# Changing the order of DMA issues, ScalarE roundings and VectorE steps in a fused state-space and mixture-of-experts layer

## The diff under test

In the setup, the raw load of the shared expert's down weights (`raw_load_0(3)`) is issued in the turn of expert 4 and not of expert 3, that is, behind the weight and mask_up rows of expert 4. At the end of the second shared body ScalarE rounds the routed body's adapter sum (`aw_hi`) and, in batch 0, the piece qb before `exp_abs`, and issues the loads of `rep` last. On VectorE `aw_low` and the low part of qb go behind `add_down` of the body before. In the routed bodies of batch 0 ScalarE rounds qa of the next body before dq of this one, and in the first routed body before `log_w` too, where VectorE also makes its low part before `rest_of_w`, `softplus` and `delta_u`.

```diff
@@ SyncE, setup
                 if e == 1:
                     raw_load_0(0)
                     raw_load_0(1)
-                elif e < 4:
-                    raw_load_0(e)
+                elif e == 2:
+                    raw_load_0(2)
+                elif e == 4:
+                    raw_load_0(3)
@@ ScalarE, shared_1
                 if pre_:
                     dt_evac(b + 1, range(HC))
+                aw_hi(s + 1)
+                if b == 0:
+                    hi("qb", 2)
+                if pre_:
+                    exp_abs(b + 1)
+                if b == 0:
+                    hi("gm2", 2)
+                if pre_:
                     for n in range(NREP):
                         rep_load(b + 1, n)
-                    exp_abs(b + 1)
-                aw_hi(s + 1)
-                if b == 0:
-                    hi("gm2", 2)
-                    hi("qb", 2)
@@ ScalarE, routed
                 h_hi(s, 0)
+                if split_next:
+                    hi("qa", s + 1)
+                if more and e == 0:
+                    log_w(nb)
                 if split_here:
                     hi("dq", s)
-                if more and e == 0:
-                    log_w(nb)
-                if split_next:
-                    hi("qa", s + 1)
@@ VectorE, shared_1
                 aw_first(s + 1)
-                aw_low(s + 1)
-                if b == 0:
-                    lo_piece("qb", 2)
@@ VectorE, routed
                 add_down(s - 1)
+                if e == 0:
+                    aw_low(s)
+                    if b == 0:
+                        lo_piece("qb", s)
@@
                 if split_here:
                     lo_piece("dw", s)
+                if split_here and e == 0:
+                    lo_piece("qa", s + 1)
                 if more and e == 0:
                     rest_of_w(nb)
                     softplus(nb)
@@
                 if split_here:
                     lo_piece("dq", s)
-                if split_next:
+                if split_next and e > 0:
                     lo_piece("qa", s + 1)
```

## The program it belongs to

```python
xs = silu(conv(in_proj_w @ ctx) + conv_b)                 # u, 512 channels x 512 steps
delta = softplus(dt_proj_w @ (x_proj_w @ xs)[:16] + dt_proj_b)
state = state * exp(delta * A) + (delta * u) * B_t        # 16 states per channel, 512 steps
y = sum_n(state * C_t) + D * u
x = x + tanh(g_xattn) * (y * silu(layernorm(x))).T

x1 = layernorm(x)                                         # the experts' input
w = soft weights (8 per expert) of the top 6 of 64 scores
def expert(...):
    xe = x1 + w @ mask_up.T
    gate = silu(fused_linear(xe, gate_W, gate_qa, gate_qb, gate_scale, w))
    up   = fused_linear(xe, up_W, up_qa, up_qb, up_scale, w)
    return fused_linear(gate * up, down_W, down_qa, down_qb, down_scale, w)
x = x + tanh(g_ffn) * (sum_f(expert_f * scalar_f) + shared(x1))
# fused_linear: x @ W.T + scale * (((x @ qa) * w) @ qb)
```

## Baseline

| | |
|---|---|
| time, median of 3 | 1757.23 us |
| the profiled execution's own time | 1758.0 us |
| its span | 1756.2 us |
| PE (matmul) busy | 1596.8 us, 91% |
| DVE (VectorE) busy | 1257.7 us, 72% |
| ACT (ScalarE) busy | 590.0 us, 34% |
| POOL (GpSimd) busy | 809.0 us, 46% |
| bytes moved by DMA | 365.12 MB, mean 208 GB/s |
| setup, 118.52 to 135.50 us | PE busy 16.39 us, DVE 15.73 us of 16.98 us |
| setup, 135.50 to 152.00 us | PE busy 5.81 us, DVE 7.85 us of 16.50 us |
| batch 0, 286.0 to 327.2 us | PE busy 31.09 us, DVE 16.38 us of 41.20 us |
| batch 0, first routed body, 327.2 to 373.4 us | PE busy 39.38 us, DVE 33.11 us of 46.20 us |
| batch 0, second routed body, 373.4 to 420.1 us | PE busy 40.06 us, DVE 46.56 us of 46.70 us |

### Profiler output for the unedited kernel

One profiled execution on the slowest core, in us unless ns is written; L12 is line 12 of the kernel. 1 busy time (PEld: TensorE's weight loads), 2 busy tenths in 40 slices (PEclk: granted clock), 3 DMA queues, 4 the chain that ended last, 5 costly groups with the idle time before them and its releaser, 6 DMA issues.

```text
span 1756.2 us, 19105 instructions
## 1 busy us (share of the span) xinstructions
PE 1596.8 (91%) x6856; PEld 1171.7 (67%) x6856; DVE 1257.7 (72%) x1629; ACT 590.0 (34%) x909; POOL 809.0 (46%) x524
## 2 busy tenths in 40 slices
PE   4686878798978889999999999999999999999999
PEld 2342456566656567767777778777777787777776
DVE  5897847489999995659899866488989744333333
ACT  5532334443344333443243323433343311111111
POOL 2475613189989880118878801078788200000000
PEclk7788989989888999999999999999999999999999
DMA  3354725786768756476766535765677447556652
GB/s 134 128 170 155 267 85 169 254 282 246 273 240 274 261 215 266 159 233 209 259 226 242 208 149 190 246 227 205 209 251 252 150 175 238 187 172 224 220 187 81
DMA packets 109885, 365.12 MB, mean 208 GB/s; under 512 B 20000, under 2 KB 45600, under 8 KB 94048
## 3 DMA queue, kind: packets, MB, share of 16 engines
q1 hardware_dynamic: 100320, 330.09, 53.9%
q10 hardware_dynamic: 9472, 33.82, 5.6%
HBM read 293.62 MB, written 70.25 MB: 207 GB/s over the span
## 4 chain that ended last, share of the span: by engine, by line
PE 59%; DVE 27%; issue 5%; ACT 4%; DMA 3%; POOL 2%; SPq 1%; ACTq 0%; DVEq 0%; POOLq 0%
PE b_g L643 13%; PE b_u L643 13%; DVE ring L1370 6%; DVE ring L1375 4%; PE b_u L736 4%; PE b_q L689 3%; PE b_d L736 3%; PE b_g L736 3%; PE b_q L736 3%; PE b_g L707 2%; DVE tt L1344 2%; PE b_g L674 2%; DVE hhl L1347 2%; DVE xx L1344 2%; PE b_d L626 2%
## 5 line engine op out<-in xcount | busy, mean ns | idle before, releaser
L1267 POOL TENSOR_TENSOR ring<-du,rep 128x512 f32<-128x512 f32 x256 | 391.8, 1535 | 187.9 <-DVE du L1444 116.2
L643 PE MATMUL b_g<-xnb,gm 128*128 128x512 f32 (+1 forms) x1440 | 358.8, 398 | 2.1 <-DVE xnb L1347 1.5
L643 PE MATMUL b_u<-xnb,gm 128*128 128x512 f32 (+1 forms) x1440 | 352.1, 393 | 7.5 <-DVE xx L1344 7.5
L1276 POOL TENSOR_TENSOR yx<-yx,ring 128x512 f32<-128x512 f32 x192 | 283.9, 1479 | 102.7 <-DVE ring L1375 102.7
L1370 DVE TENSOR_TENSOR_SCAN ring<-b_a,ring 128x512 f32<-128x512 f32 x256 | 309.8, 1210 | 22.2 <-POOL ring L1267 14.1
L643 PEld LDWEIGHTS b_g<-xnb,gm 128*128 128x128 f32 (+1 forms) x1440 | 254.0, 180 | 91.3 <-issue 26.1
L643 PEld LDWEIGHTS b_u<-xnb,gm 128*128 128x128 f32 (+1 forms) x1440 | 258.6, 180 | 80.4 <-DVE xx L1344 9.0
L869 ACT ACTIVATE b_a<-delta,a_neg 128x512 f32<-128x512 f32 x256 | 174.2, 685 | 217.5 <-DVE ring L1370 215.5
L1344 DVE SCALAR_TENSOR_TENSOR tt<-tt,b_g 128x512 f32<-128x512 f32 (+1 forms) x120 | 81.9, 683 | 226.9 <-ACT tt L869 226.5
L1375 DVE TENSOR_TENSOR ring<-ring,rep 128x512 f32<-128x512 f32 x256 | 234.1, 915 | 0.0
L869 ACT ACTIVATE tt<-b_g 128x512 f32<-128x512 f32 (+1 forms) x120 | 71.2, 593 | 334.0 <-PE b_u L674 306.7
(11 more groups left out here) (216 smaller groups left out, 2156.7 us busy)
## 6 DMA issues: line engine op xcount, KB each, us to landing
gm<-scr_gm SPq DMA_DIRECT2D x60, 1024.0 KB, 8.2
dwt<-scr_dw SPq DMA_DIRECT2D x30, 1536.0 KB, 6.8
rep<-bc_d ACTq DMA_DIRECT2D x64, 512.0 KB, 5.2
gm<-scr_gm SPq DMA_DIRECT2D x30, 768.0 KB, 4.4
dqt<-scr_dq SPq DMA_DIRECT2D x24, 896.0 KB, 9.2
scr_gm<-gm SPq DMA_DIRECT2D x20, 1024.0 KB, 7.3
scr_dw<-dwt SPq DMA_DIRECT2D x10, 1536.0 KB, 6.0
qat<-scr_qa SPq DMA_DIRECT2D x24, 512.0 KB, 10.7
```

The lines of the kernel that those rows point to most:

```text
L643: i = mm(out_b[0:IW[m], :], w, v, start=(n == 0), stop=(n == 11 and not is_routed(s)))
L1267: v.tensor_tensor(ring[:, T % NRING], du[:, T % 4, :], rep[:, N % NREP, 0], ALU.mult).then_inc(pool_dbu, 1)
L1276: v.tensor_tensor(yd, yd, ring[:, T % NRING], ALU.add).then_inc(pool_y, 1)
```

## On the chip

About level: a run takes 0.31% less time than it did.

The changed kernel takes 1750.56 us (median of six, 1749.54 to 1753.08) against 1757.03 us of the kernel before in the same comparison (median of six, 1753.07 to 1758.81): 0.9969 of it, with a 95% interval of 0.9956 to 0.9981. The medians are 6.5 us apart, and the ratio is worth 5.4 us of 1757; the forecast's sum was 11.5 us. The time lies near the slow end of the forecast range, with about half of the gain that was forecast. The profiled execution took 1752.74 us, its span is 1750.9 us.

What follows compares the result with a forecast made beforehand. TensorE was taken to bound from the sixteenth slice on, with waits ahead of that in setup and batch 0. The sum was 1757.2 - 7.5 - 3.5 - 0.5 = 1745.7 us, predicted as 1746 us, within 1740.5 to 1751.5.

Steps and rivals of the forecast that it cites:

- the term of 3.5 us for the first routed body: First routed body of batch 0: earlier sums and earlier low part of qa together give 3 to 4 us, taken as 3.5.
- the likeliest case: Whole kernel: gains in setup, first routed body and batches 1 and 2 lead to 1746 us; chance of faster 0.9.
- The wait for the mask_up rows goes and 7.5 us are gained: Setup: TensorE's 10.1 us wait for expert 4's mask_up rows, with 7.42 us of transfer on the chain, gives 7.5 us.
- The late down weights may stall the scan at tile 38: Setup, slower side: late down weights stall that scan as much as the mask rows did; part of the 0.03 chance of slower.
- The early sums and the low part of qa in the first routed body give 3.5 us: First routed body of batch 0: TensorE's waits of 6.2 us for sums and 6.58 us for qa go, only partly gained.
- Tanh comes 2.1 us earlier, because the down weights arrive when they did: First routed body, ScalarE: tanh follows the rounding of down weights arriving at 330.32, so it gains 2.1 us, not 6.2.
- VectorE loses 1.75 us from between delta_u and its hidden step: First routed body of batch 0: the 1.75 us low part of qa leaves that place on VectorE.
- the strongest way to the other side: Seven bodies: qa's rounding holds ScalarE 1.5 to 2 us each, and tile 38 stalls; about 1759 us, slower chance 0.03.
- TensorE waits for the hidden step instead of qa: First routed body of batch 0: TensorE's 6.58 us wait for qa goes, but it then waits for VectorE's hidden step.
- Batches 1 and 2 give 0.5 us: Batches 1 and 2: earlier sums are worth at most the remaining 1.3 us of their waits; 0.5 us taken.

Runs made afterwards that it cites:

- the setup's part alone: The kernel before with only the raw load of the down weights moved to the turn of expert 4: 1751.46 us against 1758.12 us, ratio 0.9962.
- the bodies' part alone: The changed kernel with the setup's raw load back in the turn of expert 3: 1757.64 us against 1758.12 us of the kernel before, ratio 1.0000.
- second trace: The changed kernel itself run again, nothing altered, beside the kernel before: 1751.98 us against 1757.89 us, ratio 0.9967.

## Review

### Why the prediction was right about the direction and wrong about the size

The main cause of the measured 6.5 us is the setup: with the raw load of the down weights one turn later and nothing else changed, the kernel was 6.7 us faster (ratio 0.9962, interval 0.9948 to 0.9976); with everything but that it was not measurably faster (ratio 1.0000, 0.9990 to 1.0009). What failed is the term of 3.5 us for the first routed body: it held the arrival of the down weights fixed, while the same edit made them 1.8 to 3.0 us later, and it left out of the likeliest case that ScalarE would wait for qa ahead of log_w. In the times below, the first product of qa is the first of the twelve near the end of the second shared body of batch 0.

- *The wait for the mask_up rows goes and 7.5 us are gained.* Right. TensorE had waited 10.1 us for rows that were queued behind a load which waited for GpSimd. The distance between the scans of tiles 34 and 35 fell from 9.86 to 2.81 us, by 7.05 us. The 10.1 us were not all to be had, since VectorE still worked for the first 4 us of that wait and stood for 8.05 us only; the forecast had taken the 7.42 us of transfer that the chain showed.
- *The late down weights may stall the scan at tile 38.* They did not: in the trace after, ScalarE rounds them at 150.56 us without a wait for their load, and the scans of tiles 38 and 39 are 2.8 us apart, as before.
- *The early sums and the low part of qa in the first routed body give 3.5 us.* This step failed: the body gave nothing that shows. In four traces that have the changed order of the routed body and issue the loads of rep last, the first scan of the next batch stood 63.0, 63.1, 63.4 and 64.7 us behind the first product of qa, and 63.1 us in the kernel before. In a fifth, with gm2 and the loads of rep early, it stood at 60.9 us.
- *Tanh comes 2.1 us earlier, because the down weights arrive when they did.* The forecast held that arrival fixed. The same edit moved it: relative to that first product their rounding began 28.5 us behind before and 30.4 to 31.5 us behind after, so tanh was between 0.4 us earlier and 0.8 us later. The rest of the reasoning was right: tanh now follows that rounding by 1.4 us instead of 3.6 us, which is 2.2 us. Two things moved the arrival, one behind the other. The rounding of gm2 (the third piece of the gate and up weights) now stood behind qb and exp_abs (22.1 instead of 17.1 us), and the raw load waits for gm2's low part; it was issued 1.8 and 2.8 us later. With gm2 put ahead again, the load was issued 1.8 us earlier than before the change and still came late, since the three loads of rep (the scan's B and C, broadcast), 512 KB each, had been moved right in front of it: 9.6 us from issue to landing (5.8 us in the kernel before). With these too back in their old place it took 5.7 us, the rounding began at 28.1 us, the first scan at 60.9 us, and the kernel took 0.9945 of the time before. That is 9.7 us of 1758, and 3.0 us more than the setup's part alone; the intervals of the two ratios (0.9933 to 0.9957 and 0.9948 to 0.9976) overlap, so the 3.0 us are an estimate. It is near the 3.5 us of the forecast.
- *VectorE loses 1.75 us from between delta_u and its hidden step.* Right, and it was lost again on log_w. In each of the seven other traces the first scan is shifted by what the table load ahead of log_w is shifted, less the 1.75 us wherever the low part of qa was moved ahead, within 0.1 us: with the bodies' part alone +1.7 and 0.0, in the changed kernel +3.2 and +1.5, in its second trace +1.9 and +0.2. The chain through this body is log_w, rest_of_w, softplus, delta_u, and in these three log_w was 1.7 to 3.2 us later.
- *Why log_w was later.* The forecast had the reason, but only as the strongest way to the other side: the rounding of qa, put ahead of log_w, waits for a raw load that is issued 5.1 us behind that of the down weights (328.27 us, rounded at 335.96 us), and ScalarE's list stands for 2.71 us (1.51 us in the second trace). With log_w ahead of it the table load followed the hidden step at once, and the first scan came 1.9 to 3.2 us earlier than in the changed kernel, even with the 1.75 us paid again. That this wait costs something was right, that it lay outside the likeliest case was not. In the other bodies ScalarE waited for such a load 0.5 us in all in the first trace and not at all in the second, against the 1.5 to 2 us a body of that rival. Log_w first, together with gm2 and the loads of rep early, was not run.
- *TensorE waits for the hidden step instead of qa.* Right: 8.8 us (b_d behind hhl) in place of 6.58 us. Counted from the first product of qa, TensorE was 8.2 us earlier at its next products of qa, in the first routed body (44.1 against 52.3 us), and none of it reached the first scan.
- *Batches 1 and 2 give 0.5 us.* Right in kind, too small. From the first transposes of x at the end of batch 0 to the last matmul, the six traces with the changed order at the end of the second shared body take 1069.9 us, the kernel before 1071.1 and the one with the setup's part alone 1071.0 us: 1.2 us. The forecast had put 1.3 us of waits for the sums into these batches. But 0.9 us of that lies in batch 0 ahead of the first routed body and stands there still, and only 0.4 us lay in batch 1 and is gone; what the rest of the 1.2 us comes from was not followed up.

So 7.5, 3.5 and 0.5 us were forecast, and the traces show 7.05, between -1.5 and 0.0, and 1.2 us. The middle figure is read at the first scan of batch 1 and is no sharper than that: from the first product of qa to the second group of these transposes the changed kernel's traces and that of the bodies' part alone take 383.5, 382.5 and 381.8 us, and the two traces with the old order 383.4 and 382.7 us. That what the bodies lost in batch 0 and won in batches 1 and 2 cancels fits the times, which tell nothing finer than 1.8 us.

A load on SyncE's queue thus landed 3.9 us later (9.6 against 5.7 us from issue to landing) for 1,536 KB put on ScalarE's queue 2.0 us ahead of it. With the loads of rep right in front, ScalarE's queue moved 262 packets from 318 to 322 us, with all 16 engines busy, and SyncE's queue none, although its load was issued at 317.86 us; with the loads of rep 8 to 10 us ahead, SyncE's queue moved 233 packets in the same stretch. The Trainium skill, page "DMA: Bandwidth & Descriptors", section "Queues, rings and completion order", states that the queues of SyncE and ScalarE each own one ring on each of the same 16 engines, and that an engine takes packets from its rings in turn. The trace agrees that both queues draw on the same engines; turns it does not show in these 4 us, in which the later load only waited, and here the measurement decides.

### What to carry to other kernels

When an edit reorders one engine's list, don't hold the arrival of a transfer fixed: follow each operation that moves later to the transfers that it releases or issues. A wait that goes on the busiest engine is worth only what the chain behind it gains; here 8.2 us at TensorE's qa were worth nothing, because the down weights came later and ScalarE's list had been made to wait for a transfer that is issued later still. Put an operation whose input comes by a late transfer behind those whose inputs are there, unless it heads the chain itself.

### What the runs showed of the hardware

In the eight traces the engines run the same instructions up to scan tile 31 of the setup, and yet reach its scan between 131.85 and 135.49 us. Their first scans already start between 58.84 and 60.12 us. Another part goes with TensorE's granted clock in the products of the mask: a group of eight took 2.53 us in most cases and up to 4.68 us in some. Two groups of eight products of the same shape in the trace after:

```profile
126.39 3.98 PE L628 MATMUL b_d<-raw,tt 128*128 128x352 f32 x8
...
132.77 2.53 PE L628 MATMUL b_d<-raw,tt 128*128 128x352 f32 x8
```

A wait of 3.00 us for VectorE had ended 1.2 us before the first, and it ran partly at the lower of the two clock levels, 1.2 and 2.4 GHz (a mean granted clock of 0.64 of full speed over its 3.98 us); the second came behind 6 us of unbroken products, at 1.00. Two traces of a kernel are therefore not to be compared to a microsecond by absolute time. Distances between neighbouring events serve better, though even these differed by up to 1.3 us between the two traces of the changed kernel.

A change of ScalarE's function table cost what its row says and no more:

```profile
335.96 0.63 ACT L871 ACTIVATE qat<-raw 128x512 fp32r<-128x512 f32 x1 [2.71 <-DMA raw<-in_rr]
336.61 1.28 ACT L871 ACT_TABLE_LOAD   x1
337.90 2.01 ACT L871 ACTIVATE yx<-z 128x1024 f32<-128x1024 f32 x2
```

In this timeline, of the changed kernel, the rounding of qa ends at 336.59 us, the load takes from 336.61 to 337.89, and the logarithm starts at 337.90 us, 1.31 us in all. The Trainium skill, page "ScalarE: Activation LUTs", section "What ACT_TABLE_LOAD costs", gives 2.66 us for such a switch, 1.38 us of it a drain; here the measurement decides, and the drain does not show.
